# Windowed attention by half the heads of a group, with output mix and reciprocals folded into the transposition

**Trace summary.** How to read it: one execution, slowest core, us unless ns; L and a number is a source line. 1 busy time by engine, 2 the same in 40 slices (tenths; PEclk the granted TensorE clock), 3 DMA queues, 4 the chain that set the end, 5 groups by cost and what they waited for, 6 DMA issues and landing times. The chain is left out here.

```text
span 459.9 us, 13826 instructions
## 1 busy us (share of the span) xinstructions
PE 413.0 (90%) x4874; PEld 271.7 (59%) x4874; DVE 301.0 (65%) x858; ACT 243.4 (53%) x912; POOL 208.9 (45%) x240
## 2 busy tenths in 40 slices
PE   0509899999989899999999999999999999989895
PEld 0205456665644566777667776776766676656663
DVE  3790889889992344766757667676676666667553
ACT  1303556665643344756755675675566466645451
POOL 3204445458834544354445544654455544544200
PEclk9999999999989757999999999999999999999999
DMA  7999614302211843554645554565546555555310
GB/s 236 413 331 356 214 34 130 73 35 67 84 60 48 171 111 80 147 120 122 125 127 129 142 149 129 135 146 140 129 117 146 139 133 126 126 135 142 100 51 29
DMA packets 67731, 62.37 MB, mean 136 GB/s; under 512 B 27003, under 2 KB 59819, under 8 KB 67152
## 3 DMA queue, kind: packets, MB, share of 16 engines
q0 software_dynamic: 20608, 31.64, 26.1%
q1 hardware_dynamic: 44272, 26.38, 20.9%
q10 hardware_dynamic: 2784, 3.48, 2.2%
HBM read 58.15 MB, written 15.76 MB: 161 GB/s over the span
## 5 line engine op out<-in xcount | busy, mean ns | idle before, releaser
L597 DVE TENSOR_REDUCE work<-ps 128x1 f32<-128x176 f32 x256 | 75.0, 334 | 81.9 <-PE ps L862 80.7
L348 POOL DMA_INDIRECT win<-fresh,widx x64 | 68.2, 1066 | 120.6 <-DMA win<-cache,widx 105.2
L714 ACT ACTIVATE work<-ps,work 128x176 f32<-128x176 f32 x256 | 102.3, 410 | 4.4 <-DVE work L597 4.4
L618 DVE COPY work<-ps 88x512 f32<-88x512 f32 x128 | 87.4, 683 | 2.7 <-PE ps L871 2.0
L871 PE MATMUL ps<-cst,work 128*88 128x128 f32 x512 | 84.7, 290 | 0.2 <-ACT work L714 0.2
L341 POOL DMA_INDIRECT win<-cache,widx x64 | 67.8, 1059 | 30.6 <-issue 23.8
L706 ACT COPY work<-ps 128x352 f32<-128x352 f32 x64 | 29.0, 452 | 80.4 <-PE ps L846 70.6
L871 PEld LDWEIGHTS ps<-cst,work 128*88 128x88 f32 x512 | 50.8, 126 | 34.3 <-issue 33.0
L862 PE MATMUL ps<-work,qt 32*64 32x176 f32 x1024 | 70.2, 345 | 0.0
L816 PE MATMUL ps<-wqkv_sb,work 128*128 128x512 f32 x128 | 63.5, 620 | 0.0
L714 ACT ACTIVATION_READ_ACCUMULATOR work<-ps,work 128x1 f32 x256 | 53.1, 207 | 0.0
(11 more groups left out here) (137 smaller groups left out, 562.6 us busy)
## 6 DMA issues: line engine op xcount, KB each, us to landing
work<-win SPq DMA_DIRECT2D x256, 44.0 KB
fresh<-win SPq DMA_DIRECT2D x2, 2048.0 KB, 9.4
out<-work SPq DMA_DIRECT2D x32, 128.0 KB
xall<-x SPq DMA_DIRECT2D x2, 1024.0 KB, 14.7
fresh<-work ACTq DMA_DIRECT2D x1, 2048.0 KB, 28.2
xall<-x SPq DMA_DIRECT2D x1, 2048.0 KB, 19.7
d_w<-xmix SPq DMA_DIRECT2D x2, 512.0 KB, 5.4
wc<-d_w SPq DMA_DIRECT2D x2, 512.0 KB, 8.5
```

The source lines that it names most:

```text
L348: pool.indirect_dma_start(out=win[0:WP, r].rearrange("p o e -> p (o e)"), out_offset=None, in_=partv[1], in_offset=bass.IndirectOffsetOnAx ...
L597: ins = v.tensor_reduce(nmax[U % 4][:, u:u + 1], ps[first + u][:, 0:KEYS], AX.X, ALU.max, negate=True)
L618: v.tensor_copy(pts[j % 4][0:WP, :], pspt[j % 2][0:WP, :]).then_inc(s_pc, 1)
L714: e = a.activation(prob[U % 3][:, u].rearrange("p c k -> p (c k)"), ps[2 * (U % 2) + u][:, 0:KEYS], ACT.Exp, bias=nmax[U % 4][:, u:u + 1], ...
```

**Starting point.**

- time, median of 3 runs: 458.64 us (452.49 to 461.04)
- profiled execution: 461.74 us, its span 459.9 us
- TensorE busy in the span: 413.0 us (90%)
- VectorE, ScalarE, GpSimd busy: 301.0, 243.4, 208.9 us
- TensorE busy between 200 and 320 us: 118.95 of 120 us, granted clock 1.00
- VectorE, ScalarE, GpSimd busy there: 79.57, 76.28, 59.34 us
- granted clock from 160 to 185 us: 0.62

**Task.**

```python
x = x + einsum('bct,bcd->bdt', x, w0[conditions])
q, k, v = x @ Wq.T, x @ Wk.T, x @ Wv.T            # 8, 4 and 4 heads of 32
q, k = rope(rms(q) * (1 + q_scale), pos), rope(rms(k) * (1 + k_scale), pos)
k_blocks, v_blocks = blocks with k and v written at pos   # block = 16 positions
k_all, v_all = k_blocks[block_tables], v_blocks[block_tables]
scores = einsum('bghtd,bgsd->bghts', q, k_all) * SCALE
allowed = (kpos <= pos) & (kpos > pos - 128)
p = softmax(where(allowed, scores, -inf))
x = x + einsum('bghts,bgsd->bghtd', p, v_all) @ Wo.T
x = x + einsum('bct,bcd->bdt', x, w2[subjects])
x = x + einsum('bct,bcd->bdt', x, w3[subjects]) + bias[subjects]
```

**Patch.** A unit is now one query head of each key head for all four entries (two units per group, four PSUM banks each). A partition of a window holds 8 positions instead of 4, so one gather fetches all four entries. The mask is made on GpSimd and added by VectorE, together with the row extremum. The exponentials are taken from SBUF. In place of a transposition against the identity, the exponentials are the stationary operand of products with the combined mix of layers 2 and 3, scaled by the reciprocals of the sums on GpSimd. The products with V then give the mixed output, and the mix of x itself and the output projection add up in one PSUM tile. In the first six steps TensorE also computes products that nobody reads. The V part is moved by 16 DMAs per group of 22 partitions each.

```diff
-RUN = 4
+RUN = 8
-WP = 2 * WQ
+WP = TB * WQ
-NU = 4 * NT
-NW = 2 * NT
-RING = 8
-VRING = 4
+NU = GSZ * NT
+CHUNKS = KEYS // WP
+RING = 4
+VRING = 3
+SRING = 3
 # SyncE
-            def values(W):
-                r, m = W % RING, W % VRING
-                sp.wait_ge(s_win[r], 16 * (W // RING + 1))
-                wait(sp, s_pv, W - VRING + 1)
-                for e in range(2):
-                    for o in range(2):
-                        sp.dma_start(vals[m][WQ * o:WQ * (o + 1), e], win[WQ * e:WQ * (e + 1), r, o:RUN:2, P:2 * P]).then_inc(s_vals[m], 16)
+            def values(n):
+                r, m = n % RING, n % VRING
+                sp.wait_ge(s_win[r], 16 * (n // RING + 1))
+                wait(sp, s_pv, n - VRING + 1)
+                for b in range(TB):
+                    for o in range(WP // WQ):
+                        sp.dma_start(vals[m][WQ * o:WQ * (o + 1), b], win[WQ * b:WQ * (b + 1), r, o:RUN:WP // WQ, P:2 * P]).then_inc(s_vals[m], 16)
 # GpSimd
+            def mask(n):
+                wait(pool, s_mk, n)
+                nc.gpsimd.tensor_scalar(dist, kappa, upper[:, n:n + 1], reach[:, n:n + 1], ALU.max, ALU.subtract).then_inc(s_dist, 1)
+                nc.gpsimd.tensor_scalar(near, kappa, lower[:, n:n + 1], None, ALU.min).then_inc(s_dist, 1)
+                wait(pool, s_max, GSZ * (n - 3) + GSZ)
+                pool.wait_ge(s_dist, 2 * n + 2)
+                nc.gpsimd.tensor_tensor(masks[n % 3], near, dist, ALU.subtract).then_inc(s_mk, 1)
+            def scaled_mix(u):
+                pool.wait_ge(s_rl, u + 1)
+                wait(pool, s_pt, u - 1)
+                nc.gpsimd.tensor_tensor(mixr[u % 2], mix[:, u // GSZ]...broadcast_to([P, G, 2 * T]),
+                                        rinv[u % 2].unsqueeze(2).broadcast_to([P, G, 2 * T]), ALU.mult).then_inc(s_mr, 1)
 # VectorE
-                for u in range(2):
-                    ins = v.tensor_reduce(nmax[U % 4][:, u:u + 1], ps[first + u][:, 0:KEYS], AX.X, ALU.max, negate=True)
+                for g in range(G):
+                    ins = v.tensor_tensor_reduce(prob[u % SRING][:, g], ps[g][:, 0:KEYS], masks[u // GSZ % 3], -1.0, MASKED * 256,
+                                                 ALU.add, ALU.min, accum_out=nmax[u % SRING][:, g:g + 1])
-                    v.tensor_copy(pts[j % 4][0:WP, :], pspt[j % 2][0:WP, :]).then_inc(s_pc, 1)
+                    v.tensor_copy(pts[0:WP, j % 4].rearrange("p r q e t -> p r (q e t)"), pspt[0:WP]).then_inc(s_pc, 1)
 # TensorE
-                for u in range(2):
-                    bank = ps[2 * (U % 2) + u]
-                    mm(bank[:, 0:KEYS], select[:, k], masks[n % 3], start=True, stop=False)
-                for e in range(2):
-                    for u in range(2):
-                        ...
-                        last = mm(bank[64 * e:64 * e + 64, 0:KEYS], qt[r:r + HD, n, 2 * k + e]..., kt[W % 4][r:r + HD, :, e, :], start=False, stop=True)
+                for b in range(TB):
+                    for g in range(G):
+                        r = slice(HD * g, HD * (g + 1))
+                        last = mm(ps[g][T * b:T * (b + 1), 0:KEYS], qt[r, n, b, h], kt[n % 2][r, :, WQ * b:WQ * (b + 1)], start=True, stop=True)
-                for u in range(2):
-                    for c in range(2):
-                        last = nc.tensor.transpose(pspt[U % 2][0:WP, P * (2 * u + c):P * (2 * u + c + 1)], prob[U % 3][:, u, c], ident)
+                for g in range(G):
+                    for c in range(CHUNKS):
+                        for r in range(2):
+                            first = 2 * T * (CHUNKS * g + c)
+                            rows = slice(2 * T * r, 2 * T * (r + 1))
+                            last = mm(pspt[0:WP, r, first:first + 2 * T], prob[u % SRING][rows, g, WP * c:WP * (c + 1)],
+                                      mixr[u % 2][rows, g], start=True, stop=True)
-                        last = mm(psr[:, P * k:P * (k + 1)], spr[n % 2][:, P * k:P * (k + 1)], ident, start=True, stop=True)
-                        last = mm(psm[:, 0:D], ot[n % 2][:, h]..., wo_sb[:, h, :], start=(h == 0), stop=(h == 1))
-                    mm(psm[:, 0:D], wbd2[n % 2], x2[n % 2], start=True, stop=True).then_inc(s_l2, 1)
+                mm(psw, wbd2[n % 2], xall[:, n, :], start=True, stop=False)
+                for h in range(GSZ):
+                    last = mm(psw, ot[n % 2][:, h]..., wo_sb[:, h, :], start=False, stop=(h == GSZ - 1))
+            for j in range(-4, NU + 4):
...
+                if j <= 1:
+                    idle_products(7, 2)
...
```

More of the change, by code:

```diff
@@ L38 @@
 QKV = QK + G * HD
-NU = 4 * NT
-NW = 2 * NT
-RING = 8
-VRING = 4
+NU = GSZ * NT
[3 more added lines that the diff above has]
+SRING = 3
 KRING = 8
-COLS = [("id", P), ("bm", TB), ("kap", KEYS), ("inv", HD // 2), ("iota", B * NI + 4), ("item", NI), ("sel", 2 * P),
-        ("par", 2), ("half", NW), ("four", NT), ("mod", TB), ("t", 1), ("row", 1), ("eye", T)]
+COLS = [("id", P), ("bm", TB), ("kap", KEYS), ("inv", HD // 2), ("iota", B * NI + 4), ("item", NI), ("bm2", 2), ("four", NT), ("mod", TB), ("t", 1), ("row", 1), ("eye", T)]
 COL = {}
@@ L94, in build @@
         qt = sb("qt", [P, NT, TB, GSZ, T])
-        wc = [sb(f"wc{k}", [P, NT, T]) for k in range(2)]
+        wc = sb("wc", [P, NT, T])
+        mix = sb("mix", [P, NT, 2, T])
         xmix = sb("xmix", [P, T * T])
@@ L100, in build @@
         cst = sb("cst", [P, consts.shape[1]])
-        select = sb("select", [P, 2, P], BF16)
         scales = sb("scales", [P, 2, HD])
         gains = sb("gains", [P, 2, 2, HD])
-        ropec = [sb(f"ropec{k}", [P, NT, HD]) for k in range(2)]
-        ropes = [sb(f"ropes{k}", [P, NT, HD]) for k in range(2)]
         biast = sb("biast", [P, NT])
         toki = sb("toki", [P, NT], I32)
-        widx = sb("widx", [P, 2, NW], I32)
-        centre = sb("centre", [P, NT])
+        widx = sb("widx", [P, 2, NT], I32)
+        lower = sb("lower", [P, NT])
+        upper = sb("upper", [P, NT])
         reach = sb("reach", [P, NT])
@@ L149, in build @@
         p_part = pcut(2 * WQ).rearrange("p (k j) -> p k j", k=2)
-        p_win = pcut(2 * WP).rearrange("p (k e j) -> p k e j", k=2, e=2)
-        WORK = 10304
+        p_win = pcut(2 * WP).rearrange("p (k b j) -> p k b j", k=2, b=TB)
+        WORK = 13584
         work = sb("work", [P, WORK])
@@ L174, in build @@
         sin = cut(NT * HD).rearrange("p (n e d) -> p n e d", n=NT, e=2)
+        ropec = [cut(NT * HD).rearrange("p (n d) -> p n d", n=NT) for _ in range(2)]
+        ropes = [cut(NT * HD).rearrange("p (n d) -> p n d", n=NT) for _ in range(2)]
         at[0] = 0
[L177 to L181, removed]
+        kt = [cut(RUN * WP).rearrange("p (o k) -> p o k", o=RUN) for _ in range(2)]
+        vals = [cut(TB * CHUNKS * P).rearrange("p (b c k) -> p b c k", b=TB, c=CHUNKS) for _ in range(VRING)]
+        prob = [cut(G * KEYS).rearrange("p (g k) -> p g k", g=G) for _ in range(SRING)]
+        pts = cut(4 * 2 * G * CHUNKS * 2 * T).rearrange("p (u r q e t) -> p u r q e t", u=4, r=2, e=2, t=T)
         ot = [cut(GSZ * P).rearrange("p (h b t) -> p h b t", h=GSZ, b=TB) for _ in range(2)]
         wbd2 = [cut(P) for _ in range(2)]
-        dist = [cut(KEYS) for _ in range(2)]
-        masks = [cut(KEYS // 2).bitcast(BF16) for _ in range(3)]
-        x2 = [cut(D) for _ in range(2)]
+        mixr = [cut(G * 2 * T).rearrange("p (g k) -> p g k", g=G) for _ in range(2)]
+        dist, near = cut(KEYS), cut(KEYS)
+        masks = [cut(KEYS) for _ in range(3)]
         x4 = [cut(D) for _ in range(2)]
[L188 to L191, removed]
+        nmax = [cut(G) for _ in range(SRING)]
+        rsum = [cut(G) for _ in range(2)]
+        rinv = [cut(G) for _ in range(2)]
         kv_i, con_i, sub_i, f_i, s_i, row_i = (smalli[:, k:k + 1] for k in range(6))
@@ L212, in build @@
         miss = small[:, 400:400 + SLOTS]
-        ps = [ctx.enter_context(nc.psum_tensor(f"ps{k}", [P, 512], F32)) for k in range(8)]
+        banks = ctx.enter_context(nc.psum_tensor("banks", [P, 8, 512], F32))
+        ps = [banks[:, k] for k in range(8)]
         s_cho, s_spc, s_cst = sem("choices_loaded"), sem("spread_choices_loaded"), sem("consts_loaded")
@@ L288, in _ @@
             sp.wait_ge(s_mixd[1], 16)
-            sp.dma_start(wc[1][:, :, :], mixv[1]).then_inc(s_mix[1], 16)
-            def values(W):
-                r, m = W % RING, W % VRING
-                sp.wait_ge(s_win[r], 16 * (W // RING + 1))
-                wait(sp, s_pv, W - VRING + 1)
-                for e in range(2):
-                    for o in range(2):
-                        sp.dma_start(vals[m][WQ * o:WQ * (o + 1), e], win[WQ * e:WQ * (e + 1), r, o:RUN:2, P:2 * P]).then_inc(s_vals[m], 16)
-            sp.wait_ge(s_qtc, NT)
[L300 to L304, removed]
+            sp.wait_ge(s_clear, 1)
+            for b in range(TB):
```

(259 more changed lines are left out.)

114 lines of the change are left out of this document (25 added, 89 removed).

**Forecast.** The prediction took SyncE's queue of V moves as the bound: start at 151 us, 32 groups of 14.4 us (460 us) and about 7 us of last products and store give 618 us, range 505 to 645.

**Effect.** Slower: a run takes 41.7% more time than it did.

The changed kernel takes 644.57 us (median of four runs, 642.01 to 650.00) against 459.84 us before (the three runs above and a fourth, 452.49 to 462.97), a ratio of 1.4165 with a 95% interval from 1.394 to 1.4389. It is 185 us slower. The profiled execution took 645.02 us, its span is 643.2 us.

The account below looks back on a forecast made before the run.

Parts of the forecast that it names:

- TensorE sets the pace before: Attention stage before the change: TensorE busy almost without a break, 32 groups leaving it at one per 8.74 us.
- SyncE nearly full: SyncE's queue before the change: eight V moves per group take 6.96 of 8.74 us, each issue holding it 0.82 us.
- The cause: SyncE's queue in attention: sixteen V moves per group instead of eight, each issue still 0.82 us, would set the end.
- the sum of SyncE's time: SyncE's queue: start at 151 us, 32 groups in 460 us, about 7 us of last products and store: 618 us.
- The groups: SyncE in attention: 16 x 0.87 + 0.45 = 14.4 us a group, 460 us for 32 groups.
- The tail: End of the kernel, after the groups: last products and store follow in about 7 us.
- an issue goes by the form of the move and not by its bytes: SyncE's V moves: 0.82 us seems to belong to their form, not bytes or pieces, so 22 partitions issue no faster.
- TensorE may drop to a lower clock: TensorE in attention: idle half the time, it may get a lower clock, hidden inside SyncE's 14.4 us group period.
- idle half the time: TensorE in attention: expected idle for half of the time while SyncE's queue sets the period.
- The other side's term: Attention: issue of 0.37 us, SyncE about 7 us a group, TensorE saves 1.9 us a group; about 400 us; faster: 0.15.
- The new transposition was counted as even: TensorE in attention: transposition by products needs four times the instructions with half as many rows and columns; no net cost.

**Why the prediction was right in its cause and short in its size.**

The prediction said that TensorE sets the pace before, with SyncE nearly full; that the sixteen V moves per group (eight before) would each hold SyncE's queue as long as the old ones; and that the queue would then set the end at 618 us, within 505 to 645. The mechanism came out, the size did not. From the 458.64 us that it started from it forecast a slowdown of 159 us; 185 us were measured. The median of 644.57 us stands at the very edge of the range, and as a ratio it stands beyond it: 645 us is 1.406 times 458.64 us, and 1.4165 was measured.

**The cause was right, and shown.** The kernel is slower because SyncE issues sixteen V moves per group in place of eight, at 0.82 us each whether they carry 44 or 22 partitions. With sixteen moves alone put into the old kernel, it took 634.3 us. With eight moves of the same total bytes in the new kernel (part of the V rows then come from other batch entries), it took 471.7 us. The median issue took 0.823 us at 22 and at 44 partitions and 0.843 us at 88.

**The step that failed is the sum of SyncE's time: two of its terms were too small.** It was 151 us of start, 32 x 14.4 = 460 us of groups and 7 us of tail. Measured were 147.2, 477.2 and 18.8 us, 25 us more in all.
- The groups were 17 us short. A move took 0.90 us from start to start, not 0.87: now and then an issue is longer than 0.82 us (up to 1.87). This gives about 512 x 0.03 = 15 us. What makes some issues longer was not tried. The store of the output, which now stands right behind a move, held the queue 0.49 us; in the kernel before, where the queue had stood free ahead of it, it was 0.34. That is worth some 3 us.
- The tail was 12 us short. The 7 us were put at one group's products and store, and no row was given for them; in the kernel before the same stretch had taken 12.5 us. Each store stands in SyncE's queue behind the moves of later groups, and ScalarE waits for a store before it fills that buffer again. When the moves ended, five groups' stores were still to be issued, and that took 17.0 us; ScalarE had waited 10.7 us for the first of them. How much of the tail another order of the stores would save was not tried.

**That an issue goes by the form of the move and not by its bytes held, but the form is not only that of a move within SBUF.** With the new kernel's moves cut to 16 of their 22 partitions the median issue took 0.593 us and the kernel 559.0 us. The Trainium skill, page "DMA: Bandwidth & Descriptors", section "Why a DMA increments its semaphore by 16 and not by 1", says that a DMA is shared by the largest number of engines up to 16 that divides the leading sizes of both sides, and that the issuing sequencer itself writes the rest of the semaphore's 16. By that rule 22, 44 and 88 partitions go to 11 engines, and 16 or 128 to 16. The traces agree with it. The issue took 0.82 to 0.84 us for the first three and 0.59 us for 16 partitions. The moves' semaphores record 6097 rises for the 512 moves of 22 partitions, 2978 for 256 of 44 and 1518 for 128 of 88, that is 11.6 to 11.9 each, near the 12 of eleven engines and one write by the sequencer; for 512 moves of 16 partitions they record 8111, 15.8 each. That the write costs the 0.23 us between the two kinds is not shown, so the cause inside the sequencer stays open.

**That TensorE may drop to a lower clock, and that this would hide inside the queue's period, held.** The granted clock was 0.59 between 300 and 400 us, and SyncE's queue had no gap there. TensorE was not idle half the time, as forecast: at that clock its products kept it busy 84 of those 100 us. The old kernel with sixteen moves took nearly as long without the new products and at a granted clock of 0.77 to 0.81 between 200 and 600 us. With eight moves in the new kernel the clock was 0.76 to 1.00 between 250 and 400 us.

**The other side's term, that TensorE saves 1.9 us a group (61 us in all) and the kernel then takes about 400 us, was wrong in its parts and about twice too large, and it did not reach the time.** The lines of the kernel before for the old transposition and the old scores:

```profile
L871 PE MATMUL ps<-cst,work 128*88 128x128 f32 x512 | 84.7, 290 | 0.2 <-ACT work L714 0.2
L862 PE MATMUL ps<-work,qt 32*64 32x176 f32 x1024 | 70.2, 345 | 0.0
```

The new transposition was counted as even; with four moves in the changed kernel it keeps TensorE busy 102.8 us, the old one 84.7 us. The scores got cheaper, which was not counted: 70.2 us before, 41.8 us in that run. The products that nobody reads, together with those of the same kind that the old kernel had, went from 14.8 to 26.2 us. With the mask and the spreading gone, TensorE's busy time fell from 413.0 to 380.7 us there, 32 us or 1.0 us a group. The time was 449.0 us, not the 400 us. In that run GpSimd still waited 59.2 us for moved V rows before its gather, and the chain changed between TensorE (45% of the span) and such waits; how much a deeper ring of buffers would give was not tried.

**The unread products of the first six steps** have no part in the slowdown by the trace: SyncE's moves begin at 147.16 us, together with them, and go on without a gap past them. They were not tried alone.

**What to carry to other kernels.**

Count the DMA issues of each queue per iteration, and multiply them by the distance of two issues in the timeline: a queue that is not counted as busy can be the next bound, and here it was at 80% (6.96 of 8.74 us) before the change doubled its issues. A layout that cuts the same bytes into more DMAs pays, in these runs, per DMA and not per byte. Count the wait that a store will see behind the loads of later work on its queue (here 139.1 us of ScalarE's time between 300 and 600 us); a queue of its own for the stores was not tried. A forecast's tail needs a row as much as its period does.

**What the runs showed of the hardware that was not expected.**

A DMA from SBUF to SBUF with 22, 44 or 88 partitions held SyncE's queue for 0.82 to 0.84 us in the median, one with 16 partitions for 0.59 us; in the kernel before, most loads and stores between SBUF and device memory with 128 partitions were issued in 0.34 to 0.46 us. All four kinds of move carry 1 KB per partition. From 22 to 88 KB the issue grew by 0.02 us, from 16 to 22 KB by 0.23 us, so it does not go by the size; by the rises of its semaphore, too, the move of 16 partitions is of another kind.

The same store of 128 KB held the queue 0.33 to 0.34 us where the queue had stood free ahead of it, and 0.50 us right behind a move of 22 partitions. The stores of the changed kernel (shortest, median and longest in ns):

```profile
L302 SPq DMA_DIRECT2D out<-work x32: 332/495/499, 219.1 to 641.0; - x32
```

The score products of 32 rows by 32 columns (2048 instructions) kept TensorE busy 41.8 us in the run with four moves at a mean granted clock of 0.94, the ones of 32 by 64 columns in the kernel before (1024 instructions) 70.2 us at 0.96, for the same number of scores: by these rows the smaller tiles overlapped more.
